# Expert masks of two routed layers: spread by DMA into SBUF instead of multiplied out into PSUM

## The edit

The routing weights stay float32. They are transposed in two products instead of fourteen, copied to SBUF once, and stored in DRAM by two DMAs per image and layer. For each unit two DMAs then spread an expert's row of weights over 64 partitions each into one of three SBUF slots, and the weighing reads that slot. The mask products are gone, as are the five VectorE operations per routing that split the weights into three bfloat16 parts. The bias product of pY is one float32 product in place of three bfloat16 ones, with its weights loaded by a DMA per group. The logits have the bank that held the masks, and are computed in four pieces as the groups of `dual` become ready. In the first window of each layer the weighings begin five half ticks later and lie closer together.

```diff
-ROUTE_OPS = {"f": 24, "b": 28}
+ROUTE_OPS = {"f": 19, "b": 23}
...
+        ahead = 0 if tag in started else 5
...
+            half = max(2 * tick - 2 + ahead, free[-MSLOTS] if len(free) >= MSLOTS else 0)
+            if tuple(pair[:2]) not in groups:
+                groups.add(tuple(pair[:2]))
+                put_half(half, st, "bias_in", *pair[:2])
+            put_half(half, st, "mask_in", *pair)
             for wh in range(WH):
-                half = 2 * tick + 3 + S * (WH * u + wh) // (WH * n)
-                put_half(half, st, "expert_mask", *pair, wh)
+                half = 2 * tick + 3 + ahead + (S - ahead) * (WH * u + wh) // (WH * n)
                 put_half(half + 1, st, "expert_weigh", *pair, wh)
+            free.append(half + 2)
...
+            def weights_out(body, a, t):
+                sp.wait_ge(*nth(f"wT_done_{t}", a))
+                dst = weights_d[t].rearrange("a e j p -> j a e p")
+                sp.dma_start(dst[0:8], wT[t][:, 0, :]).then_inc(sems[f"weights_stored_{t}"], 16)
+                sp.dma_start(dst[8:JJ], wT[t][32:128, 1, :]).then_inc(sems[f"weights_stored_{t}"], 16)
+
+            def bias_in(body, a, t, j):
+                j0, n = GROUPS[j]
+                if j == 0:
+                    sp.wait_ge(*nth(f"weights_stored_{t}", a, 32))
+                slot = int(body.use[("bias", t, j)][0][-1])
+                sp.dma_start(bias[:, slot, :n * TILE], ...).then_inc(sems[f"bias_loaded{slot}"], 16)
+
+            def mask_in(body, a, t, j, e):
+                u, slot = body.nth("unit", t, j, e), mask_slot(body, t, j, e)
+                ago = min(body.use[("unit", t, j, e)][1], MSLOTS - 1)
+                sp.wait_ge(*upto("weighed", WH * (u - ago)))
+                rows_ = weights_d[t].rearrange("a e j p -> e a (j p)")
+                for two in range(2):
+                    src = rows_[e if t == "f" else 2 * e + two, :, j0 * TILE:(j0 + n) * TILE]
+                    sp.dma_start(mask[two * 64:two * 64 + 64, slot, :, :n * TILE],
+                                 src.unsqueeze(0).broadcast_to([64, WH, n * TILE])).then_inc(sems[f"mask_loaded{slot}"], 16)
...
             def expert_weigh(body, a, t, j, e, wh):
...
-                dve.wait_ge(*upto("w_ready", WH * u + wh + 1))
-                dve.tensor_tensor(hid[:, slot, :n], hid[:, slot, :n], pW[:, :n], ALU.mult).then_inc(sems["weighed"], 1)
+                dve.wait_ge(*upto(f"mask_loaded{m}", 32 * (body.nth("mask", t, j, e) + 1)))
+                dve.tensor_tensor(hid[:, slot, :n], hid[:, slot, :n], mask[:, m, wh, :n], ALU.mult).then_inc(sems["weighed"], 1)
...
-            def expert_mask(body, a, t, j, e, wh):
-                pe.wait_ge(*upto("weighed", WH * body.nth("unit", t, j, e) + wh))
-                mm(pW[:, :m], pick[...], wT[t][:, c0:c0 + m], start=True, stop=True).then_inc(sems["w_ready"], 1)
...
             def expert_out(body, a, t, j, e):
...
-                    for p in range(PARTS):
-                        mm(pY[:, :m], obias[t][:, p, :, :]..., wT[t][:, c0:c0 + m], start=(p == 0), ...)
+                    pe.wait_ge(*upto(f"bias_loaded{slot_}", 16 * (body.nth("bias", t, j) + 1)))
+                    mm(pY[:, :m], obias[t][:, :, :]..., bias[:, slot_, :m], start=True, ...)
```

More of the change, by code:

```diff
@@ L52 @@
 FACTOR_LEAD = 0.00510582561
-PARTS = 3
-PROWS = PARTS * WH * E
+MSLOTS = 3
 HBANKS, HSLOTS, NST = 2, 12, 4
 GS, CSLOTS, CPARTS = 2, 4, 1
-WT_TILES = [(0, 5), (5, 5), (10, 4)]
 ROUTE_STEPS = 5
@@ L118, in route @@
             put(tick + n, stage, "route", tag, n)
-        for j in range(len(WT_TILES)):
-            put(tick + ROUTE_STEPS + j // 2, stage, "weights_t", tag, j)
+        put(tick + ROUTE_STEPS, stage, "weights_t", tag)
+        put(tick + ROUTE_STEPS, stage, "weights_out", tag)
     put(6, "B", "rms1")
@@ L126, in ticks @@
     put(24, "B", "ln_add")
-    for j in range(NG):
-        put(25 + j // 2, "B", "dual", "b", j)
-    put(26, "B", "logits", "b")
+    for j, tick in enumerate((25, 25, 26, 26)):
+        put(tick, "B", "dual", "b", j)
+        put(tick + j % 2, "B", "logits", "b", j)
     route("b", "B", 27)
@@ L143, in ticks @@
     norm("t", "F", 25, 26, 28, 29, 31)
-    for j in range(NG):
-        put((33, 33, 33, 34)[j], "F", "dual", "f", j)
-    put(34, "F", "logits", "f")
+    for j, tick in enumerate((33, 33, 34, 34)):
+        put(tick, "F", "dual", "f", j)
+        put(tick + j % 2, "F", "logits", "f", j)
     route("f", "F", 35)
@@ L156, in ticks @@
              "f": [("F", "f", j, e) for j in range(NG) for e in range(E)]}
+    free, started, groups = [], set(), set()
     for tick, tag, n in WINDOWS:
@@ L184 @@
 SHARED = {"pre_in": ("xc", "z"), "pre_proj": ("bc", "dt"), "post_out": ("",), "cstack": ("",),
-          "conv_t": ("",), "y_t": ("",), "dual": ("",), "logits": ("",), "weights_t": ("",), "mstack": ("",)}
+          "conv_t": ("",), "y_t": ("",), "dual": ("",), "weights_t": ("",), "mstack": ("",)}
 class Body:
@@ L211, in __init__ @@
                     seen += 1
+                if name == "logits" and args[1] == 0:
+                    take("logit", ("logits", args[0]), stage)
+                if name == "bias_in":
+                    take(f"bias{(self.count['bias0'] + self.count['bias1']) % 2}", ("bias", *args), stage)
                 if name == "expert_in":
+                    take(f"mask{self.count['unit'] % MSLOTS}", ("mask", *args), stage)
                     take("unit", ("unit", *args), stage)
@@ L231, in bank @@
         return int(self.use[key][0][-1])
-BUFFERS = ("misc0", "misc1", "unit", "y", "ychan", "square")
+BUFFERS = ("misc0", "misc1", "unit", "y", "ychan", "square", "logit", "bias0", "bias1",
+           *(f"mask{n}" for n in range(MSLOTS)))
 def plan():
@@ L245, in plan @@
         if stop - start > 1:
-            assert body.odd == odd and all(body.last[b] == last[b] for b in ("misc0", "misc1", "y", "ychan"))
+            assert body.odd == odd and all(body.last[b] == last[b] for b in ("misc0", "misc1", "y", "ychan", "logit"))
         base = {r: base[r] + (stop - start) * body.count[r] for r in BUFFERS}
@@ L282, in build @@
         hbias = {"f": sb("hbias_f", [128, E]), "b": sb("hbias_b", [128, E // 2])}
-        obias = {t: sb(f"obias_{t}", [128, PARTS, WH, C], BF16) for t in "fb"}
-        pick = sb("pick", [128, WH * E, C], BF16)
+        obias = {t: sb(f"obias_{t}", [WH * E, WH, C]) for t in "fb"}
         pickm = sb("pickm", [128, 2 * S], BF16)
@@ L319, in build @@
         first = sb("first", [TILE, G, E])
-        wgt = sb("wgt", [TILE, G, E])
+        wgt = {t: sb(f"wgt_{t}", [TILE, G, E]) for t in "fb"}
         small = sb("small", [TILE, G])
-        wcat = {t: sb(f"wcat_{t}", [TILE, JJ, PARTS, WH * E], BF16) for t in "fb"}
-        wT = {t: sb(f"wT_{t}", [128, HALF], BF16) for t in "fb"}
+        wT = {t: sb(f"wT_{t}", [128, 2, TILE]) for t in "fb"}
+        mask = sb("mask", [128, MSLOTS, WH, WIDE])
+        bias = sb("bias", [WH * E, 2, WIDE])
         hid = sb("hid", [128, HSLOTS, WIDE])
@@ L337, in build @@
         rest = sb("rest", [128, WIDE])
-        obf = {t: b[0:PROWS, 0:WH * C].rearrange("p (a c) -> p a c", a=WH) for t, b in (("f", ex), ("b", dt))}
         bc = sb("bc", [128, 2, WIDE], BF16)
@@ L345, in build @@
         residual_d = nc.dram_tensor("residual_d", (TILE, JJ * WH * C), F32, kind="Internal").ap()
+        weights_d = {t: nc.dram_tensor(f"weights_{t}_d", (WH, E, JJ, TILE), F32, kind="Internal").ap() for t in "fb"}
         pB = [pb(f"pB{n}") for n in range(2)]
         pH = [pb(f"pH{n}") for n in range(HBANKS)]
-        pW, pY = pb("pW"), pb("pY")
+        pL, pY = pb("pL"), pb("pY")
         pM = [pb(f"pM{n}") for n in range(2)]
@@ L376, in build @@
             sem(f"exp_{t}")
-            sem(f"wT_done_{t}", len(WT_TILES))
+            sem(f"wT_done_{t}")
+            sem(f"weights_stored_{t}", 32)
             sem(f"y_copied_{t}", NG)
@@ L388, in build @@
         sem("acc_done", NCH * (S - 1))
-        for n in ("misc_ready0", "misc_ready1", "h_ready", "gelu_done", "w_ready", "weighed", "expert_done", "sq_read",
+        for n in ("misc_ready0", "misc_ready1", "h_ready", "gelu_done", "logits_ready", "weighed", *(f"bias_loaded{n}" for n in range(2)),
+                  *(f"mask_loaded{n}" for n in range(MSLOTS)), "expert_done", "sq_read",
                   "loaded", "set_pool", "set_dve", "set_pe", "set_act"):
@@ L417, in run_jobs, with mask_slot @@
                         parts[name](body, body.image[stage], *args)
+        def mask_slot(body, *unit):
+            return int(body.use[("mask", *unit)][0][-1])
         def cols(k):
@@ L452, in load @@
                 loads[0] += 16
-            sp.wait_ge(sems["set_pool"], 11)
+            sp.wait_ge(sems["set_pool"], 6)
             with nc.allow_non_contiguous_dma(reason="small weights, once"):
@@ L488, in _ @@
                 for tag, src in (("f", b2), ("b", bb2)):
[L489 to L492, removed]
+                    for wh in range(WH):
```

(69 more changed lines are left out.)

29 lines of the change are left out of this document (4 added, 25 removed).

## The computation

```python
x = x + conv3x3(ln(x))
t = ln(x); probs = softmax(t @ gate_w + gate_b)
cw = top-2 of probs, zero elsewhere                       # tokens x 8
x = x + sum_e cw[:, e] * (gelu(t @ W1[e] + b1[e]) @ W2[e] + b2[e])
x = x + mamba(ln(x))          # h = dA*h + dBu; y = sum over 16 states of h*C
t = ln(x); rw = top-2 of softmax(t @ router_w.T), scaled to sum 1
x = x + t + sum_e rw[:, e] * (gelu(t @ w1[e] + b1[e]) @ w2[e] + b2[e])
```

## Where the time went without the edit

| | before |
|---|---|
| median of three runs, us | 15504.4 |
| profiled execution, us | 15562.02 |
| its span, us | 15560.2 |
| VectorE busy, us (share) | 12367.5 (79%) |
| TensorE busy, us (share) | 9426.5 (61%) |
| ScalarE busy, us (share) | 8253.7 (53%) |
| GpSimd busy, us (share) | 6723.9 (43%) |
| mean granted TensorE clock | 0.707 |
| q1, the queue of all loads and stores: MB, share of 16 engines | 933.01, 19.9% |
| chain that ended last: VectorE, TensorE, issue | 40%, 28%, 17% |

### Its profile

How to read it: one execution, slowest core, us unless ns; L and a number is a source line. 1 busy time by engine, 2 the same in 40 slices (tenths; PEclk the granted TensorE clock), 3 DMA queues, 4 the chain that set the end, 5 groups by cost and what they waited for, 6 DMA issues and landing times.

```text
span 15560.2 us, 170286 instructions
## 1 busy us (share of the span) xinstructions
PE 9426.5 (61%) x33479; PEld 3529.0 (23%) x33479; DVE 12367.5 (79%) x20284; ACT 8253.7 (53%) x15380; POOL 6723.9 (43%) x5792
## 2 busy tenths in 40 slices
PE   5566556665556655566655566555665556665555
PEld 1222222222222222222222222222222222222221
DVE  4888888888788887888787878778887788877886
ACT  3555555555555555555555555555555555555553
POOL 2444444344444444444444444444444444444443
PEclk7676777777677777677776777677776677767766
DMA  1212222212222122222122221222212222212221
GB/s 29 68 54 64 60 64 69 59 57 64 59 67 66 53 65 60 62 68 61 55 63 61 68 62 56 61 62 65 65 53 64 60 63 67 60 57 61 62 68 51
DMA packets 527884, 946.10 MB, mean 61 GB/s; under 512 B 252048, under 2 KB 257344, under 8 KB 526656
## 3 DMA queue, kind: packets, MB, share of 16 engines
q1 hardware_dynamic: 526656, 933.01, 19.9%
HBM read 875.04 MB, written 57.80 MB: 60 GB/s over the span
## 4 chain that ended last, share of the span: by engine, by line
DVE 40%; PE 28%; issue 17%; ACT 4%; DMA 2%; DVEq 2%; POOL 1%; SPq 1%; ACTq 0%; POOLq 0%
DVE pB L1122 10%; DVE pB L1119 8%; PE pH L1260 7%; DVE state L1107 7%; PE pY L1292 6%; DVE hid L1059 4%; PE pM L1327 3%; PE pY L1214 2%; DMA xin<-in_x_dram 2%; ACT hid L764 2%; PE pW L1274 2%; PE pB L1337 1%; PE pM L1233 1%; DVE ysum L1132 1%; PE pM L1189 1%
## 5 line engine op out<-in xcount | busy, mean ns | idle before, releaser
L645 POOL TENSOR_TENSOR ysum<-ysum,state 128x448 f32<-128x448 f32 (+1 forms) x3584 | 3635.4, 1014 | 6057.0 <-DVE state L1107 6028.5
L1122 DVE TENSOR_TENSOR_SCAN pB<-dA,pB 128x448 f32<-128x448 f32 (+1 forms) x4096 | 4010.0, 979 | 422.6 <-DVE pB L1119 0.5
L1119 DVE TENSOR_TENSOR pB<-dtx,pB 128x448 f32<-128x448 f32 (+1 forms) x4096 | 2300.7, 562 | 752.1 <-PE pB L1337 724.7
L1059 DVE TENSOR_TENSOR hid<-hid,pW 128x448 f32<-128x448 f32 (+1 forms) x3072 | 1710.0, 557 | 1485.1 <-PE pW L1274 839.1
L1337 PE MATMUL pB<-bc,pickm 128*128 128x448 bf16 (+1 forms) x4096 | 1714.6, 422 | 1779.5 <-DVE state L1107 1533.4
L838 ACT ACTIVATE dA<-dt,A 128x440 f32<-128x440 f32 (+1 forms) x4096 | 2152.0, 604 | 636.8 <-POOL dt L626 498.9
L1107 DVE TENSOR_TENSOR state<-pB,rows_b 128x448 f32<-128x448 f32 (+1 forms) x4096 | 2290.0, 559 | 73.2 <-DVE pB L1122 7.4
L764 ACT ACTIVATE hid<-pH,hbias_f 128x336 f32<-128x336 f32 (+1 forms) x2048 | 1089.5, 583 | 1533.6 <-PE pH L1260 1529.6
L1274 PE MATMUL pW<-wT_f,pick 128*128 128x336 bf16 (+1 forms) x2048 | 840.1, 410 | 1028.8 <-DVE hid L1059 968.4
L1292 PE MATMUL pY<-hid,wout_f 128*64 128x448 f32 (+1 forms) x4096 | 1262.2, 706 | 257.4 <-DVE hid L1059 256.8
L1260 PE MATMUL pH<-dual_f,win_f 64*128 64x448 f32 (+1 forms) x4096 | 1194.3, 667 | 234.7 <-ACT hid L764 230.9
(11 more groups left out here) (196 smaller groups left out, 15038.9 us busy)
## 6 DMA issues: line engine op xcount, KB each, us to landing
rows_b<-rows_d SPq DMA_DIRECT2D x1024, 448.0 KB, 3.8
rows_b<-rows_d SPq DMA_DIRECT2D x1024, 336.0 KB, 3.5
xin<-in_x_dram SPq DMA_DIRECT2D x128, 196.0 KB
residual_d<-x SPq DMA_DIRECT2D x32, 784.0 KB, 4.9
x<-residual_d SPq DMA_DIRECT2D x32, 784.0 KB, 9.8
out_dram<-x SPq DMA_DIRECT2D x128, 196.0 KB
rows_d<-rest SPq DMA_DIRECT2D x128, 28.0 KB, 1.5
rows_d<-rest SPq DMA_DIRECT2D x128, 21.0 KB, 1.5
```

The source lines that it names most:

```text
L645: TT(ysum[:, k % 2, :n], before, state[:, t % NST, :n], ALU.add).then_inc(sems["acc_done"], 1)
L1059: dve.tensor_tensor(hid[:, slot, :n], hid[:, slot, :n], pW[:, :n], ALU.mult).then_inc(sems["weighed"], 1)
L1119: dve.tensor_tensor(h, dtx[:, k % 2, :n], h, ALU.mult).then_inc(sems["dBu_done"], 1)
L1122: dve.tensor_tensor_scan(out=h, data0=dA[:, s, :n], data1=h, initial=0.0, op0=ALU.mult, op1=ALU.add).then_inc(sems["scan_done"], 1)
```

## Measured

Change in run time: -2.3%.

The changed kernel took 15167.9 us, the median of four runs (15158.78 to 15176.17), against 15511.77 us for the kernel before in the same comparison: a ratio of 0.9771, 95% interval 0.9748 to 0.9795. It is 344 us faster; forecast were 1194 us.

The account below looks back on a forecast made before the run. VectorE was taken to bound the kernel, busy for 12367.5 of 15560.2 us. The sum was 15504 - 1445 - 103 + 350, about 14310 us, between 13950 and 14900 us 8 times in 10.

Parts of the forecast that it names:

- 103 us of routing work saved: VectorE in 64 routings: three casts and two subtractions fewer in each, some 103 us less.
- gave 350 us back: Allowance added to the time for late C rows, a lower TensorE clock and new waits for B or GELU: 350 us.
- the 1445.5 us go: VectorE ahead of the weighings: with masks in SBUF, loaded two units ahead, waits of 1445.5 us for mask products vanish.
- B would come somewhat earlier: TensorE no longer stands behind weighings, so the spread of B, awaited 724.7 us by VectorE, comes somewhat earlier; no gain sized.
- the conversion of freed time into waits for B or GELU: Each unit still passes TensorE, ScalarE and VectorE in order, so part of the freed time becomes waits; within the 350 us.
- late rows of C: Sync queue shared with masks and paced by weighings: 0.5 us more on 4096 steps costs 2050 us, about 16000 us total.
- the lower clock: TensorE does less, so a lower granted clock may lengthen the products left on the path; within the 350 us.
- the weighing was to cost what it did, 557 ns: VectorE's multiplication with the mask: its duration should stay at 557 ns with the mask in SBUF.

## Review

### Why the prediction was wrong

The prediction took the wait of VectorE for mask products, 1445.5 us, as time that goes when the masks come by DMA, added 103 us of routing work saved, gave 350 us back, and came to 14310 us. The direction was right; the gain was 344 us instead of 1194 us, and 15167.9 us lies above the range.

The step that failed is the first: that the 1445.5 us go. They did vanish from the line of the weighings (its idle time fell from 1485.1 to 106.7 us), but most of that was not a wait for the mask. **The main cause of the small gain is that VectorE was waiting for TensorE's list, and went on waiting for it under another name.** In each step of the scan TensorE spreads a row of B for VectorE to multiply with. Both the mask product and this spread of B stood in one list behind logits, transposes and expert products; the mask was only the first that VectorE asked for. With the mask products and their wait taken out of the kernel before, and nothing put in their place, the time fell by 581.5 us, not by 1445.5, and VectorE's wait for B rose from 724.7 to 1502.0 us. In the changed kernel it rose to 1196.0 us.

The prediction also said that B would come somewhat earlier, because TensorE no longer stands behind weighings. The wait for B grew by 471 us instead, and TensorE still stood behind weighings: such waits came to 1924.3 us before (1285.6 us ahead of mask products, 638.7 us ahead of the experts' second product), and to 1441.7 us after, all ahead of the second product.

The prediction did name the conversion of freed time into waits for B or GELU, but sized it, together with late rows of C and the lower clock, at 350 us. What came back shows in VectorE's busy and idle time, which make up its span. In the two profiled executions the waits for mask products fell by 1445.5 us. Against that, the idle time ahead of the multiplication with B rose by 583 us (752.1 to 1334.9), that ahead of the logits by 105 us (26.8 to 131.7), that for DMAs by 206 us (77.4 for rows of C, 76.7 for masks, 51.8 for the input), and busy time by 166 us. That leaves 386 us, and the span fell by 398.9 us.

That the cause is in the main the work in the list, and not B's place in it, two runs show. With B spread ahead of the jobs that stood before it at the end of each step of the scan, the wait for B in the changed kernel fell to 405.1 us and the time did not fall (15228.69 us): waits for other TensorE results grew instead. With the experts' first product made cheap on TensorE (1892 to 700 us), the changed kernel took 14828.85 us, 339 us less. The list is not all of it: in the changed kernel, of 1321.5 us of waits that ended with a B product, 420 us lie between the start of that product and the start of VectorE's multiplication, 0.6 us a time, and no run took these away.

The second miss: the weighing was to cost what it did, 557 ns. It takes 657 ns, and the difference is worth 279.7 us: the changed kernel that reads one operand of the weighing from PSUM instead of SBUF took 14888.23 us, with 553 ns for each. With the mask in SBUF both inputs lie there, and 403 weighings that began during a GpSimd instruction took over 700 ns, up to 3394. The Trainium skill (SBUF — State Buffer, section "Who interferes with whom") says that a VectorE instruction with two SBUF inputs contends with a GpSimd instruction that reads SBUF. The trace agrees: all 403 began beside one, and with one operand in PSUM none took over 623 ns.

The other terms held better. The saved routing work is the 103 us that were forecast: VectorE's busy time rose by 166 us, the 269 us of the weighings less 103. The fear of late rows of C was right in kind and small: they are waited for 77.4 us, and leaving nearly all mask loads out won 111.5 us in all. TensorE's mean granted clock did fall, from 0.707 to 0.675; what that alone costs no run shows.

The prices of single runs need not add up: 581.5 for the wait less 279.7 for the shared access and 111.5 for the loads leaves 190 us of the 344 measured, and what the rest of the change does (fewer bias products and transposes, logits in pieces, later first weighings) was not run apart.

### What to carry to other kernels

A wait that ends with a product of TensorE can be a wait for all that stands ahead of it in TensorE's list. Before counting it as won, look in the timeline at what stands directly behind that product and who asks for it next: here it was the spread of B, 0.4 us behind the mask, and with the mask products taken out its wait grew by 777 us, more than half of the 1445.5 us. And when an operand moves from PSUM to SBUF, look at what GpSimd does at that time: two SBUF inputs cost 100 ns on the mean of each weighing here.

### What was not expected of the hardware

A weighing of 448 columns, 0.62 us elsewhere, took 3.39 us beside GpSimd, while the DMA traffic left the weighings alone: 657 ns on the mean with the mask loads (104 GB/s), 668 ns without them (64 GB/s). GpSimd was held up as well: its busy time rose from 6723.9 to 6880.2 us with the masks in SBUF, and was 6730.2 us with one operand in PSUM. A column of PSUM read again and again was as quick an operand as full rows of 448 or 336 columns, 553 against 557 ns on the mean. And cheaper products on TensorE went with a lower mean granted clock: 0.622 with the experts' first product in bfloat16, against 0.675, while in the first layer the experts' second product rose from 713 to 781 ns on the mean.
